# Deep-and-cross tower on one core: preparing the next step ahead of the last two chunks, and loading layer 2's weights in pieces

### Which function is being tuned?

```python
e = jnp.stack([tbl_0[ids[:, 0]], ..., tbl_38[ids[:, 38]]], axis=1)      # 1024 x 39 x 16
X0 = Xi = e
for W in [W0, W1]:                                   # (39*39, 128), (39*128, 128)
    z = jnp.einsum('bmd,bnd->bdmn', X0, Xi)
    Xi = jnp.einsum('bdp,po->bod', z.reshape(b, 16, 39 * mi), W)
    res.append(Xi)
z = jnp.sum(jnp.concatenate(res, axis=1), axis=-1)   # 1024 x 256
h = jnp.concatenate([z, dense_ctx], axis=1)
h = jnp.maximum(h @ W_top1 + b_top1, 0.0)            # 272 -> 512
h = jnp.maximum(h @ W_top2 + b_top2, 0.0)            # 512 -> 256
y = h @ W_top3                                       # 256 -> 1
```

### What was edited?

On all three engines the preparation of step s+1 is moved into step s. VectorE's `prepare(s + 1)` goes from behind chunk 6 to a place behind chunk 5's multiply and chunk 4's low half, ahead of chunk 6's multiply. ScalarE makes its two parts ahead of chunk 6, and its copy of the first factor ahead of `copy_x1`. TensorE takes the first factor's pick and picks 0 and 1 of step s+1 ahead of chunk 5 of layer 1, and pick 2 between chunks 5 and 6. Layer 2's weights come in four loads, released by the parts of steps 0 to 3 instead of one released by step 1's; the perceptron's weights wait for the parts of steps 4 and 5 and have their own semaphore.

```diff
@@ sync
-            sp.wait_ge(hi_ready, 2)
-            sp.dma_start(w1_sb[:, :, :], w1.rearrange("(m n) o -> n m o", n=NO)).then_inc(weights_loaded, 16)
+            for i in range(W1_LOADS):
+                sp.wait_ge(hi_ready, i + 1)
+                m = slice(i * W1_FIELDS, min((i + 1) * W1_FIELDS, NF))
+                sp.dma_start(w1_sb[:, m, :], w1.rearrange("(m n) o -> n m o", n=NO)[:, m, :]).then_inc(w1_loaded, 16)
+            sp.wait_ge(hi_ready, W1_LOADS + 1)
             sp.dma_start(weights[:, WT1_AT:WT2_AT].rearrange("p (c h) -> p c h", h=H1),
                          wt1.rearrange("(c p) h -> p c h", p=P)).then_inc(weights_loaded, 16)
+            sp.wait_ge(hi_ready, W1_LOADS + 2)
             sp.dma_start(weights[:, WT2_AT:WTD_AT].rearrange("p (c h) -> p c h", h=H2),
                          wt2.rearrange("(c p) h -> p c h", p=P)).then_inc(weights_loaded, 16)
@@ tensor
             keep_busy(24)
+            pick_first(0)
+            pick(0, 0)
+            pick(0, 1)
+            pick(0, 2)
+            pe.wait_ge(ws_ready, 4)
             for s in range(STEPS):
-                pick_first(s)
-                pick(s, 0)
-                pick(s, 1)
-                pick(s, 2)
-                if s == 0:
-                    pe.wait_ge(ws_ready, 4)
                 fill(s, 0)
 ...
                 layer1(s, 4)
                 fill(s, 6)
+                if s + 1 < STEPS:
+                    wait_made(s, 5)
+                    pick_first(s + 1)
+                    pick(s + 1, 0)
+                    pick(s + 1, 1)
                 layer1(s, 5)
+                if s + 1 < STEPS:
+                    wait_made(s, 6)
+                    pick(s + 1, 2)
                 layer1(s, 6)
@@ scalar
+            copy_first(0)
             for s in range(STEPS):
-                copy_first(s)
                 round_high(s, 0)
 ...
                 round_high(s, 5)
-                end_fill(s, 5)
-                round_high(s, 6)
                 if s + 1 < STEPS:
                     part_high(s + 1)
                     part_mid(s + 1)
+                end_fill(s, 5)
+                round_high(s, 6)
                 end_fill(s, 6)
+                if s + 1 < STEPS:
+                    copy_first(s + 1)
                 copy_x1(s)
@@ vector
                     multiply_fields(s, c)
                     if c:
                         take_low(s, c - 1)
+                    if c == 5 and s + 1 < STEPS:
+                        prepare(s + 1)
                 take_low(s, CHUNKS - 1)
-                if s + 1 < STEPS:
-                    prepare(s + 1)
                 spread_x(s)
```

More of the change, by code:

```diff
@@ L200, in build @@
         consts_loaded = sem("consts_loaded")
+        w1_loaded = sem("w1_loaded")
         weights_loaded = sem("weights_loaded")
@@ L233, in build @@
         CONSTS = 3
-        WEIGHT_LOADS = 8
+        W1_LOADS, W1_FIELDS = 4, 10
+        WEIGHT_LOADS = 7
         def split_count(n):
@@ L368, in layer2 @@
                     if g == 0:
-                        pe.wait_ge(weights_loaded, 16 * WEIGHT_LOADS)
+                        pe.wait_ge(w1_loaded, 16 * W1_LOADS)
                     pe.wait_ge(prod_ready, 2 * GROUP * (g + 1))
@@ L384, in top_layers @@
                 if i == 0:
+                    pe.wait_ge(weights_loaded, 16 * WEIGHT_LOADS)
                     pe.wait_ge(outs_ready, TOPS[u][0][-1] + 1)
```

### Where does the old version spend its time?

One profiled execution on the slowest core, in us unless ns is written; L12 is line 12 of the kernel. 1 busy time (PEld: TensorE's weight loads), 2 busy tenths in 40 slices (PEclk: granted clock), 3 DMA queues, 4 the chain that ended last, 5 costly groups with the idle time before them and its releaser, 6 DMA issues. The chain is left out here.

```text
span 477.1 us, 6870 instructions
## 1 busy us (share of the span) xinstructions
PE 424.6 (89%) x2406; PEld 278.6 (58%) x2436; DVE 321.5 (67%) x522; ACT 233.7 (49%) x437; POOL 308.3 (65%) x324
## 2 busy tenths in 40 slices
PE   4386788999897999999899999999899999999997
PEld 1053444666465656666466655666566666666696
DVE  2375888887876774687787774577787775477500
ACT  1133555556553554555655554455565555455422
POOL 5777777777777777777777777777777777100000
PEclk9769799999999999999999999999999999999999
DMA  5029101000000100000010000000000100000000
GB/s 144 6 58 266 9 7 8 6 8 7 8 7 7 8 6 7 8 9 7 6 8 8 7 8 6 8 6 9 6 9 7 8 7 8 2 1 1 1 1 0
DMA packets 13852, 8.40 MB, mean 18 GB/s; under 512 B 6517, under 2 KB 11898, under 8 KB 13818
## 3 DMA queue, kind: packets, MB, share of 16 engines
q0 software_dynamic: 10240, 2.58, 7.1%
q1 hardware_dynamic: 3578, 5.39, 4.0%
HBM read 7.94 MB, written 0.00 MB: 17 GB/s over the span
## 5 line engine op out<-in xcount | busy, mean ns | idle before, releaser
L294 POOL DMA_INDIRECT emb<-in_tables,rows_at x320 | 308.1, 963 | 100.0 <-issue 96.3
L632 DVE TENSOR_TENSOR products<-z_ps,first 128x512 f32<-128x512 f32 x224 | 150.9, 686 | 23.3 <-PE z_ps L308 20.9
L647 DVE TENSOR_TENSOR low<-products,high 128x512 fp32r<-128x512 f32 x128 | 88.4, 691 | 37.3 <-ACT high L510 34.3
L510 ACT CAST high<-products 128x512 fp32r<-128x512 f32 x128 | 79.5, 621 | 27.5 <-DVE products L632 27.5
L376 PE MATMUL l_ps<-prod,w_sb 128*128 128x128 f32 x624 | 79.1, 278 | 0.6 <-issue 0.6
L376 PEld LDWEIGHTS l_ps<-prod,w_sb 128*128 128x128 f32 x624 | 75.0, 192 | 5.3 <-issue 4.8
L308 PE MATMUL z_ps<-x,select 64*128 64x512 bf16 (+1 forms) x219 | 47.5, 397 | 20.2 <-DVE x L622 15.1
L531 ACT COPY prod<-prod_ps 128x640 f32<-128x640 f32 x64 | 44.4, 694 | 38.8 <-PE prod_ps L360 38.8
L325 PE MATMUL x_ps<-high,ws_h 128*128 128x512 f32 x128 | 62.6, 489 | 0.3
L330 PE MATMUL x_ps<-products,ws_a 128*128 128x512 f32 x128 | 60.5, 594 | 0.0
L360 PE MATMUL prod_ps<-xb,x1t 64*128 64x160 f32 x512 | 52.7, 325 | 4.6 <-ACT x1t L522 4.5
(11 more groups left out here) (56 smaller groups left out, 375.0 us busy)
## 6 DMA issues: line engine op xcount, KB each, us to landing
emb<-in_tables,rows_at POOLq DMA_INDIRECT x320, 2.4
weights<-in_wt SPq DMA_DIRECT2D x2, 512.0 KB, 9.9
select_f<-in_select SPq DMA_DIRECT2D x1, 512.0 KB, 3.5
ws_a<-in_w0a SPq DMA_DIRECT2D x1, 448.0 KB, 4.9
ws_b<-in_w0b SPq DMA_DIRECT2D x1, 448.0 KB, 6.4
idx<-in_ids SPq DMA_DIRECT2D x1, 140.0 KB, 6.3
eye<-in_eye SPq DMA_DIRECT2D x1, 64.0 KB, 3.2
dense_sb<-in_dense SPq DMA_DIRECT2D x1, 64.0 KB, 6.6
```

The costliest lines, as they stand in the source:

```text
L294: pool.indirect_dma_start(emb[0:rows, s % EMBS, j, :], None, tables, bass.IndirectOffsetOnAxis(ap=rows_at[0:rows, s, j:j + 1].bitcast(U32) ...
L510: nc.scalar.copy(high[:, i % len(SPLIT), :], products[:, n % RING, :]).then_inc(split_high, 1)
L632: nc.vector.tensor_tensor(products[:, n % RING, :].rearrange("p (b d) -> p b d", d=D), z_bank(c)[:, :].rearrange("p (d b) -> p b d", d=D), ...
L647: nc.vector.tensor_tensor(low[:, i % len(SPLIT), :], products[:, n % RING, :], high[:, i % len(SPLIT), :], ALU.subtract).then_inc(split_lo ...
```

### What were the times without the change?

| | us |
|---|---|
| median of 3 runs | 480.76 (479.38 to 481.17) |
| profiled execution, its own time | 478.89 |
| its span | 477.1 |
| PE busy | 424.6 (89%) |
| DVE busy | 321.5 (67%) |
| POOL busy | 308.3 (65%) |
| ACT busy | 233.7 (49%) |
| granted TensorE clock, mean | 0.979 |

### What was expected?

The prediction took TensorE as the limit in the 21 steps with layer 2 and summed 480.8 + 12.6 (21 x 0.6 us) - 1 = 492.4; it predicted 492 us, between 483 and 496.

### What happened to the run time?

The kernel now needs 2.8% more time.

| | before | after |
|---|---|---|
| median, us | 480.07 (477.96 to 481.17) | 493.05 (492.6 to 494.54) |
| profiled execution: own time, span, us | 478.89, 477.1 | 493.11, 491.3 |
| ratio | | 1.0281, 95% interval 1.0237 to 1.0325 |

The account below looks back on a forecast made before the run.

Parts of the forecast that it names:

- The wait: TensorE, ahead of chunk 5 in steps with layer 2: waits for the next step's transposed parts, some 0.85 us.
- the length of the chain up to the first pick: From the start of the rest on VectorE to TensorE's first pick: 1.95 us, putting that pick at about 256.3.
- the standstill: TensorE idle between chunk 4's end at 255.44 and the first pick at about 256.3: some 0.85 us.
- the cost of a step: Each step with layer 2: next layer 2 starts at about 259.0 instead of 258.33; 0.6 us taken for overlaps.
- the head start: VectorE gets ahead, but chunk 4's low half comes no earlier, waiting for ScalarE, whose copies wait for TensorE's layer products.
- strongest rival: VectorE finishes chunk 4's low half 0.9 us earlier and the new wait vanishes: 471 us; chance of faster 0.14.
- The sum: Whole kernel: 480.8 + 12.6 - 1 = 492.4 us, with 21 x 0.6 = 12.6 us for the steps with layer 2.
- The steps without layer 2 and without the perceptron: Steps other than those with layer 2: lose the old wait, gain the new one, about nothing.
- The steps with the perceptron: Perceptron steps: give back perhaps 1 us together with the gentler weight loading.
- the gathers as running ahead throughout: GpSimd's gathers: need 308.1 + 96.3 = 404 us, run ahead of the rest and don't set the end.
- The weight loading: Gentler loading of the weights: gives back perhaps 1 us together with the perceptron steps.

### Why was the prediction right?

**The main cause.** The kernel is 2.8% slower because TensorE, which sets the pace for most of the run, now stands still for 0.80 us in each step with layer 2, between chunk 4 of layer 1 and the first pick of the next step, until VectorE has transposed the next step's parts. Before, chunks 5 and 6 (1.88 us) ran over that preparation, and only 0.30 us of it was left. Such a step grew from 12.60 to 13.22 us, and 19 of the 21 did so: 11.8 of the 14.2 us by which the profiled execution grew. When the picks were moved behind chunk 5 and nothing else was changed, the kernel took 472.9 us instead of 493.1; when the preparation was cut to the high part and the order left alone, it took 472.2 us. Without the wait a step took 12.27 and 12.23 us, so the wait costs a little more than the 0.80 us that the rows show: 0.95 to 0.99 us.

**The wait was sized right.** The prediction started from the end of chunk 4's low half and added the length of the chain up to the first pick, read from the trace before, 1.95 us; it came to 1.91 us (261.33 to 263.24). It put the standstill at 0.85 us, measured 0.80, and the cost of a step at 0.6 us, measured 0.62.

**That the head start would be worthless was right.** The prediction's strongest rival, a faster kernel, was that VectorE, fed earlier, would also finish chunk 4's low half earlier. It didn't. From the start of layer 2's first matmul of a step to the start of that low half, it is 7.91 us before (245.73 to 253.64), 7.92 after, and 7.91 in both kernels without the wait. ScalarE's queue holds the copies of TensorE's layer products ahead of chunk 4's high half, so this point is tied to TensorE. VectorE's lead became a wait for ScalarE: 93.3 us in all, where it had been 37.3.

**Terms that were off.** The sum counted all 21 steps with layer 2, 21 x 0.6 = 12.6 us. It was 19 x 0.62 = 11.8 us: step 31 prepares nothing, and step 9, which in the kernel before waited for a gather, became 1.4 us shorter (14.58 and 13.21 us). The steps without layer 2 and without the perceptron were taken as nothing, and two of them cost 0.5 us each (four steps around step 16, three of them with layer 2, took 49.12 us before, 218.49 to 267.61, and 51.50 after, 222.22 to 273.72: 2.38 more, of which 3 x 0.62 is 1.86). TensorE now transposes layer 1's result right behind chunk 6 there and waits 0.68 us for ScalarE's copy of it, in seven steps 4.7 us in all, where it waited 0.3 us before; the two kernels without the standstill have this wait too. The steps with the perceptron gave nothing back (from layer 2 of step 11 to that of step 13 it is 34.21 us before and 34.83 after, and step 11's 0.62 us is all of the difference).

**What the prediction left out.** It took the gathers as running ahead throughout. They don't set the end, but both kernels wait for them early on. In the kernel after, the parts of steps 3 to 5 start 1.4 to 1.5 us behind the last gather's issue, as do those of steps 0 and 1, which the trace marks as released by a gather; from step 6 on it is 2.1 us and more. So step 5's parts could come only 0.7 us earlier than before (81.64 and 82.33), while its first pick now stands 1.8 us further ahead of layer 2 (2.70 instead of 0.87 us), with chunks 5 and 6 between. And there TensorE, idle for 1.36 us just before that pick, had a granted clock of 0.50 from 85 to 88 us, where the kernel before had 1.00: two matmuls of chunk 5 took 2.07 us instead of 1.12, and from the pick to layer 2 it took 4.35 us. So layer 2 of step 5 starts 2.8 us later than before.

The errors offset each other, and that the sum landed so near is luck: it gave 11.6 us on top of 480.8, 492.4; the medians moved by 13.0, to 493.05.

**The weight loading.** The prediction let it and the perceptron steps give back perhaps 1 us. In the old order the four loads gave nothing (ratio 1.0047, if anything slower), since the kernels with that order still waited for a gather at step 9 or 10 anyway. In the new order a step of 13.22 us is a little longer than ten gathers (320 took 320.3 + 99.9 us with the idle time, 13.13 us for ten). From step 6 on the parts never wait for a gather, and an early delay goes straight to the end: with one big load instead of four the changed kernel took 495.8 us, and its profiled execution was 2.4 us longer.

The Trainium skill, page "Perfetto Trace Analysis", section "Identifying the Most-Contended Engine", says that matmul busy time doesn't tell how near TensorE is to its limit and names weight-load busy time, beside the share of peak arithmetic, as the better sign. Here both busy shares say the same: 89% to 87% and 58% to 56%, less of each, so time was added without work. The same page's "Optimization Strategy" is to find the gaps on the limiting engine, see what ends them, and make that start sooner or finish faster. The kernel whose preparation was cut to the high part agrees (472.2 us). The one with the picks behind chunk 5 shows another way, with as much gained (472.9 us): nothing started sooner, only more work was put ahead of the wait.

### What carries over to other kernels?

When work for the next step is pulled ahead on the limiting engine, compare the time its input is ready with the time the engine arrives at it: each piece of independent work that moves behind the wait no longer hides it. Ask what ties the start of the preparation; here it was an in-order queue on a third engine that followed TensorE itself, so running ahead elsewhere gained nothing. Look for the earliest place at which the wait is already over. Of the two places tried here that was the one a chunk later: 12.27 us a step instead of 13.22, and 1.3% faster than the kernel before.

### What did the runs show of the hardware?

In steps with layer 2, putting three bf16 picks ahead of an fp32 chunk and one between two chunks cost TensorE nothing that the step's length shows: 12.23 us with them so, 12.27 us with all four between the chunks, and 12.60 us less a gap of 0.30 us with all four behind both.

Cutting a 2.5 MB weight load into four raised the direct loads' packets from 3578 to 7370, while their share of DMA time was 4.0% and 3.8%. What changed was the speed of the gathers beside it. With one load and its followers, 274 to 361 GB/s for about 12 us, step 2's parts began at 47.9 us in the old order and at 47.7 us in the new one; with the pieces they began at 46.1 and 44.6 us.

TensorE's granted clock was 0.50, the lower of its two levels, from 85 to 88 us of the kernel after and 1.00 there in the kernel before; from 82 to 84 us TensorE had been busy for 0.81 us in the one and for 2.00 us in the other.
